# A conv, attention and FFN kernel: layer-norm parts, whole projection items and the weighing at other half units

## The edit

With 24 units an image, `V_UNITS` is (10, 11, 16, 17, 22, 23). The second half's mean goes from unit 11, e = 1 to unit 13, e = 0, and its centring to n = 1 to 3 of unit 13. `WHOLE` names the half in which a unit's whole item stands: before, units 10, 11, 16 and 17 had it in e = 0 (and unit 3 in e = 1); after, 10, 16 and 17 in e = 0, 11, 13 and 3 in e = 1. The steps of 1/std are spread: eps and the first turn in units 16 and 17, the power at the start of 17 and 18, the turn back at n = 5 of 17 and 18. `normalise`, `z_high` and `z_low` stand one at a time over more units. In odd units `stage_low` comes at n = 7, behind the inversion of the sum. In half units without an item, the weighing by values stands between score tiles 1 and 2 and that by ones between 2 and 3, no longer both behind tile 3.

```diff
             return ot if in_prologue(m) else std_turned
         V_UNITS = [FIRST + 6 * g + 4 + part for g in range(GROUPS) for part in range(2)]
-        MEAN_AT, VAR_AT = V_UNITS[0:2], V_UNITS[2:4]
+        VAR_AT = V_UNITS[2:4]
+        MEAN_AT = ((V_UNITS[0], 1), (V_UNITS[1] + 2, 0))
+        WHOLE = {V_UNITS[0]: 0, V_UNITS[1]: 1, V_UNITS[1] + 2: 1, VAR_AT[0]: 0, VAR_AT[1]: 0}
+        CENTRE_FROM = (5, 1)
         def has_wave(b, h):
             return not (isinstance(b, int) and b == n_images - 1 and h + AHEAD >= WAVES)
...
                                             start=True, stop=True, tile_position=(s * HEAD, 0))
                 last.then_inc(mx_ready, 1)
-            def weigh(b, u, e):
+            def weigh_values(b, u, e):
                 x, kh = u // 2, u % 2
                 unit_no = IU * b + u
                 g = x // 4
...
                                                 start=kt == 0, stop=False,
                                                 tile_position=(0, s * HEAD))
                 last.then_inc(pv_ready, 1)
-                pe.wait_ge(pair_ready, HG * (unit_no + 1))
+
+            def weigh_sums(b, u, e):
+                kh = u % 2
+                pe.wait_ge(pair_ready, HG * (IU * b + u + 1))
                 for s in range(HG):
                     last = nc.tensor.matmul(pv[s * HEAD:(s + 1) * HEAD, QUERIES:BANK], ones[:, :],
                                             pair[u % 2][s][:, e * QUERIES:(e + 1) * QUERIES],
...
                     part = lambda n0, n1: out_part(b - 1, u, n0, n1)
                 if u == FIRST:
                     free[id(pj)] = None
-                first_half = qkv and u in MEAN_AT + VAR_AT
-                second_half = u == KC
+                whole = 1 if u == KC else WHOLE.get(u)
                 for e in range(2):
                     scores(b, u, e, 0)
                     scores(b, u, e, 1)
+                    if load and (u, e) in MEAN_AT:
+                        mean(b + 2, MEAN_AT.index((u, e)))
                     pieces = (0, 0), (0, 0)
-                    if first_half or second_half:
-                        if e == second_half:
-                            pieces = (0, 5), (5, 9)
-                    else:
+                    if begin and whole is None:
                         pieces = ((0, 3), (3, 5)) if e == 0 else ((5, 8), (8, 9))
-                    if begin and pieces[0][1]:
+                    elif begin and e == whole:
+                        pieces = (0, 5), (5, 9)
+                    weighed = lagging(b, u, 2 - e) and (*before(b, u, 2 - e), 1 - e)
+                    if pieces[0][1]:
                         if pieces[0][0] == 0:
                             if u == FIRST:
                                 pe.wait_ge(exp_ready, FILLS * (IU * b + u) + 1)
                             begin()
                         part(*pieces[0])
-                    if load and u in MEAN_AT and e == 1:
-                        mean(b + 2, MEAN_AT.index(u))
+                    elif weighed:
+                        weigh_values(*weighed)
                     if load and u in VAR_AT and e == 1:
                         var(b + 2, VAR_AT.index(u))
                     scores(b, u, e, 2)
-                    if begin and pieces[0][1]:
+                    if pieces[0][1]:
                         part(*pieces[1])
+                    elif weighed:
+                        weigh_sums(*weighed)
                     scores(b, u, e, 3)
-                    if lagging(b, u, 2 - e):
-                        weigh(*before(b, u, 2 - e), 1 - e)
+                    if weighed and pieces[0][1]:
+                        weigh_values(*weighed)
+                        weigh_sums(*weighed)
                     if has_wave(b, 2 * u + e):
                         wave(b, 2 * u + e)
             def epilogue(b):
-                weigh(b, IU - 2, 1)
-                weigh(b, IU - 1, 0)
-                weigh(b, IU - 1, 1)
+                for u, e in ((IU - 2, 1), (IU - 1, 0), (IU - 1, 1)):
+                    weigh_values(b, u, e)
+                    weigh_sums(b, u, e)
                 for i in range(6):
                     out_project(b, i)
                     out_part(b, i, 0, 9)
...
                 dve.wait_ge(sum_inverted, INVERSE * (BLOCKS * b + x + 1))
                 nc.vector.tensor_tensor(pvs[:, 0:QUERIES], pvs[:, 0:QUERIES], inv[:, :], ALU.mult
                                         ).then_inc(att_ready, 1)
+
+            NORMALISE = ((18, 6), (19, 1), (19, 2), (20, 6), (21, 1), (22, 5))
             def prologue():
                 nc.vector.memset(top[:, :], 0.0).then_inc(const_set, 1)
...
             def unit(b, u, out_proj=True, norm=True, qkv=True, load=False):
                 def beside(n):
-                    if n == 5 and u >= FIRST and qkv:
-                        stage_low(b + 1, u - FIRST)
                     if u % 2 == 0 and n == 1 and lagging(b, u, 4):
                         attended(b, (u - 4) // 2)
-                    if load and u in MEAN_AT and n >= 5:
-                        centre(b + 2, MEAN_AT.index(u), n - 5)
-                    if load and u == VAR_AT[0] and n >= 5:
-                        invert_std(b + 2, 0, n - 5)
-                    if load and (u, n) in ((VAR_AT[1], 5), (VAR_AT[1], 7), (VAR_AT[1] + 1, 2)):
-                        invert_std(b + 2, 1, (5, 7, 2).index(n))
-                    if load and (u, n) in ((18, 3), (18, 6), (19, 1)):
-                        normalise(b + 2, 0, (3, 6, 1).index(n))
-                    if load and (u, n) in ((19, 2), (20, 6), (21, 1)):
-                        normalise(b + 2, 1, (2, 6, 1).index(n))
+                    for h in range(HALVES):
+                        k = n - CENTRE_FROM[h]
+                        if load and u == MEAN_AT[h][0] and 0 <= k < KC:
+                            centre(b + 2, h, k)
+                    if load and (u, n) in ((VAR_AT[0], 5), (VAR_AT[1], 5)):
+                        invert_std(b + 2, 0, 2 * (u - VAR_AT[0]))
                     if u % 2 and n >= 5 and lagging(b, u, 3):
                         invert_sum(b, (u - 3) // 2, n - 5)
-                    if norm and (u, n) in ((0, 6), (0, 7), (1, 1)):
-                        z_low(b + 1, 0, (6, 7, 1).index(n))
-                    if norm and (u, n) in ((1, 7), (2, 2), (2, 3)):
-                        z_low(b + 1, 1, (7, 2, 3).index(n))
+                    if n == (7 if u % 2 else 5) and u >= FIRST and qkv:
+                        stage_low(b + 1, u - FIRST)
+                    if load and (u, n) in ((VAR_AT[1], 7), (VAR_AT[1] + 1, 5)):
+                        invert_std(b + 2, 1, 2 * (u - VAR_AT[1]))
+                    if load and (u, n) in NORMALISE:
+                        normalise(b + 2, *divmod(NORMALISE.index((u, n)), KC))
+                    if norm and u < 2 * KC and n == (1 if u % 2 else 5):
+                        z_low(b + 1, u // KC, u % KC)
                 for n in range(8):
                     if n % 4 == 0 and has_wave(b, 2 * u + n // 4 - 1):
...
                         h, step = u // 2 - 6, u % 2
                         if n in (1, 5) and (step == 0 or n == 1):
                             square(b + 2, h, 2 * step + n // 5)
-                    if norm and u < 2 and n in (1, 3, 5):
-                        z_high(b + 1, u, n // 2)
-                    if qkv and u >= FIRST and n == (2 if u in MEAN_AT + VAR_AT else 6):
+                    if norm and u in (0, 2, 4) and n in (1, 5):
+                        z_high(b + 1, *divmod(u + n // 5, KC))
+                    if qkv and u >= FIRST and n == {None: 6, 0: 3, 1: 7}[WHOLE.get(u)]:
                         stage_high(b + 1, u - FIRST)
                     if u % 2 and n == 3 and lagging(b, u, 3):
                         move_pv(b, (u - 3) // 2)
...
                 for s in range(HG):
                     if load and u in (8, 9) and s == 1:
                         fold_x(b + 2, u - 8)
-                    if load and (u, s) in ((VAR_AT[0], 3), (VAR_AT[1], 3)):
-                        invert(b + 2, VAR_AT.index(u))
+                    if load and s == 0 and u - 1 in VAR_AT:
+                        invert(b + 2, VAR_AT.index(u - 1))
                     if load and 12 <= u < 16 and s == 3 - u % 2 * 2:
                         fold_square(b + 2, u // 2 - 6, 1 + u % 2)
                     if u % 2 == 0 and s == 3 and lagging(b, u, 4):
```

## The program it belongs to

```python
def _L1_attn_ref(x, Wq, Wk, Wv, Wo, bo):      # b, n, c = 8, 1024, 384; 12 heads of 32
    q = (x @ Wq.T).reshape(b, n, H, HD).transpose(0, 2, 1, 3)
    k = ...; v = ...
    scores = jnp.einsum('bhqd,bhkd->bhqk', q, k) * SCALE
    probs = jax.nn.softmax(scores, axis=-1)
    out = jnp.einsum('bhqk,bhkd->bhqd', probs, v)
    return out.transpose(0, 2, 1, 3).reshape(b, n, c) @ Wo.T + bo

t = t + _L1_attn_ref(_ln_t(t), Wq, Wk, Wv, Wo, bo)   # _ln_t: (v - mean) / sqrt(var + 1e-5) over channels
```

## Where the time went without the edit

| | us |
|---|---|
| time before, median of 3 runs | 2930.32 (2927.63 to 2931.25) |
| the profiled execution's own time | 2929.51 |
| its span | 2927.6 |
| busy in the span: TensorE / VectorE / ScalarE / GpSimd | 2624.0 / 1849.9 / 1533.7 / 1418.2 |

### Profiler output for the unedited kernel

How to read it: one execution, slowest core, us unless ns; L and a number is a source line. 1 busy time by engine, 2 the same in 40 slices (tenths; PEclk the granted TensorE clock), 3 DMA queues, 4 the chain that set the end, 5 groups by cost and what they waited for, 6 DMA issues and landing times. The chain is left out here.

```text
span 2927.6 us, 64485 instructions
## 1 busy us (share of the span) xinstructions
PE 2624.0 (90%) x23600; PEld 1287.3 (44%) x23600; DVE 1849.9 (63%) x2359; ACT 1533.7 (52%) x2602; POOL 1418.2 (48%) x1113
## 2 busy tenths in 40 slices
PE   4989756998998998998899999998679999999999
PEld 3555323444453443444444444543234444444444
DVE  6766347887887887797887887777243333333332
ACT  2333124666666665665666666666444444444443
POOL 2333054777776776777766777677511111111010
PEclk8889878999999999999999999999989999999999
DMA  4233132111212112112112112120111010101010
GB/s 153 82 117 110 67 122 84 52 31 50 77 31 95 36 36 92 39 31 96 32 42 96 30 30 74 31 73 2 40 69 43 22 44 21 43 21 43 21 43 22
DMA packets 68634, 164.41 MB, mean 56 GB/s; under 512 B 13569, under 2 KB 17470, under 8 KB 67326
## 3 DMA queue, kind: packets, MB, share of 16 engines
q1 hardware_dynamic: 68350, 160.60, 17.3%
HBM read 59.13 MB, written 37.75 MB: 33 GB/s over the span
## 5 line engine op out<-in xcount | busy, mean ns | idle before, releaser
L1372 POOL TENSOR_TENSOR b_pair<-b_ex 128x512 f32<-128x512 f32 x768 | 979.8, 1301 | 440.4 <-ACT b_ex L1244 439.2
L1244 ACT ACTIVATE b_ex<-b_st 128x512 f32<-128x512 f32 x1536 | 860.3, 597 | 463.6 <-PE b_st L913 445.7
L1079 DVE TENSOR_REDUCE b_mxp<-b_mx 128x4 f32<-128x2048 f32 x384 | 876.6, 2283 | 222.2 <-PE b_mx L929 208.2
L913 PE MATMUL b_st<-b_qst,b_kst 97*128 97x256 f16 (+1 forms) x3072 | 541.3, 280 | 58.8 <-ACT b_ex L1244 35.8
L1628 DVE TENSOR_TENSOR c_gs<-c_g,c_gs 128x512 f16<-128x512 f32 x192 | 132.7, 692 | 481.9 <-ACT c_gs L1701 481.9
L946 PE MATMUL b_pv<-b_ex,b_v 128*32 128x256 f32 x6144 | 420.7, 392 | 0.0
L1549 PE MATMUL c_hid<-c_z,c_wi 128*128 128x512 f16 x1728 | 405.3, 380 | 11.3 <-DVE c_z L1621 11.3
L1564 PE MATMUL c_acc<-c_gs,c_wo 128*128 128x512 f16 x1728 | 404.0, 379 | 0.3 <-DVE c_gs L1628 0.3
L913 PEld LDWEIGHTS b_st<-b_qst,b_kst 97*128 97x128 f16 (+1 forms) x3072 | 226.3, 98 | 367.2 <-ACT b_ex L1244 203.9
L1697 ACT ACTIVATE c_g<-c_hid,c_bias 128x512 f32<-128x512 f32 x192 | 131.3, 684 | 363.6 <-PE c_hid L1549 363.4
L1549 PEld LDWEIGHTS c_hid<-c_z,c_wi 128*128 128x128 f16 x1728 | 169.3, 98 | 227.5 <-issue 19.0
(11 more groups left out here) (169 smaller groups left out, 2758.5 us busy)
## 6 DMA issues: line engine op xcount, KB each, us to landing
a_x<-in_x SPq DMA_DIRECT2D x8, 1536.0 KB, 6.7
a_ob<-a_x SPq DMA_DIRECT2D x8, 1536.0 KB, 7.1
after_conv<-a_ob SPq DMA_DIRECT2D x24, 512.0 KB, 2.6
b_xl<-after_conv SPq DMA_DIRECT2D x8, 1536.0 KB, 7.3
b_qst<-b_staged0q SPq DMA_DIRECT2D x192, 64.0 KB, 2.0
b_kst<-b_staged0k SPq DMA_DIRECT2D x192, 64.0 KB, 2.0
b_v<-b_vstaged SPq DMA_DIRECT2D x24, 512.0 KB, 3.0
b_xr<-after_conv SPq DMA_DIRECT2D x8, 1536.0 KB, 6.6
```

What stands on the lines that cost most here:

```text
L913: last = nc.tensor.matmul(st[n % NST][:, j * QUERIES:(j + 1) * QUERIES], kst[g][0:depth, s, kt * P:(kt + 1) * P], qst[g][0:depth, s, q0:q0 ...
L1079: nc.vector.reduce_max(mxp[x % 2][:, w // 2, :, w % 2], mx[:, :, :], AX_X).then_inc(mx_taken, 1)
L1244: nc.scalar.activation(ex[u % 2][e][s][:, :], st[n % NST][:, :], ACT.Exp, scale=SCALE).then_inc(exp_ready, 1)
L1372: nc.gpsimd.tensor_tensor(pair[u % 2][s][:, :], ex[u % 2][0][s][:, :], ex[u % 2][1][s][:, :], ALU.add).then_inc(pair_ready, 1)
```

## A guess before measuring

TensorE was taken to bound the attention stage, where the change acts. Sum: 2930 - 21 - 24.5 - 6 + 10.5 = about 2889 us, rounded up to 2892 for stalls that only move; range 2860 to 2928.

## On the chip

Change in run time: -2.7%.

The changed kernel takes 2851.59 us (median of 4 runs, 2846.98 to 2854.3) against 2930.78 us before on the same chip: 0.9728 of the time, 95% interval 0.9711 to 0.9745. It is faster by 79.2 us; 38 us were forecast.

A forecast was written before the change was run, and what follows sets the result against it.

The forecast's parts named there:

- The direction: Whole kernel: faster than before, chance 0.80; within 0.2% 0.08, slower 0.12.
- the two places: Attention stage, around units 16 and 17 and in units 1 to 3: 3.5 us a turn expected back in each.
- TensorE bounds the stage and the gain comes from its idle time and the clock around it: Attention stage: TensorE busy 191.98 of 208.3 us a turn, so gain can come from 16.3 us idle and the clock.
- One z subtraction a unit returns 3.5 us a turn, 24.5 us in all: Units 1 to 3: two subtractions in a row take 3.45 us ahead of a reduction; one a unit returns 3.5 us, seven turns.
- About 6 us of clock over all turns: Clock around TensorE's idle time in the attention stage: about 6 us gained, beside the 21 and 24.5 us.
- The turn back a unit later returns 3.5 us in six turns, 21 us: Units 16 and 17: VectorE waits 4.09 us on GpSimd's power; turning back a unit later returns 3.5 us a turn.
- Whole items in second halves and the later low part cost 1.5 us a turn, 10.5 us in all: Units 11 and 13, and odd units' low part: late staging leaves the next projection's bank taken; 1.5 us a turn lost.
- Weighing between score tiles gives nothing: Weighing between score tiles: moves no work, and TensorE shows almost no wait in the last image; given no gain.

## Looking back

### Why the gain was twice the forecast

The forecast was 2892 us, in 2860 to 2928, and 2851.59 us were measured. The direction and the two places were right; the sum was not.

- **TensorE bounds the stage and the gain comes from its idle time and the clock around it: held.** In one turn the time from wave to wave changed in two places, by 7.1 us in units 1 to 3 and 3.9 us in units 16 to 19; the others are as long as before within 0.15 us, or within 0.1 us in their sum (units 10 to 13), most of them 3.65 to 3.83 us with TensorE waiting for nothing.
- **One z subtraction a unit returns 3.5 us a turn, 24.5 us in all: this step failed, and it is the main cause of the measured outcome.** With the z parts alone put back into units 0 to 2, the changed kernel took 2898.1 us: they are worth 46.5 us of the 79.2. The forecast gave back only some 60% of the 5.8 us idle in that stretch and said no reason for the rest. All of it came back, 7.1 us a turn: the waits of 0.98, 0.54 and 3.67 us went, 5.2 us, and the rest is mainly the slow half unit behind them. What was missed is how the wait arises. The score maxima have one set of banks, so once TensorE waits for them, a half unit lasts as long as VectorE's chain from one reduction to the next, if that is over TensorE's 3.7 us. In unit 2 the chain (reduction, the turn of the maxima, one multiplication, two subtractions) lasted 7.39 us, and the half unit 7.39 us. What is taken from that chain is taken from the turn, and the half units that received the subtractions had room. In the kernel before, with nothing else changed, one subtraction moved away made the half unit 5.71 us and the kernel 2917.4 us, against 2929.0 us beside it; two made them 4.02 and 2899.3 us, against 2931.95 us.
- **About 6 us of clock over all turns: mis-sized.** Behind the 3.67 us wait the kernel before had one half unit of 4.8 to 5.5 us, where 3.65 us is enough at full clock. Busy time and clock of the half unit with the wait, of the one behind it, both in the third turn, and of the one behind the 2.63 us wait in unit 16:

```profile
core 0: us, PE busy (x) PEld busy (x) DVE busy (x) ACT busy (x) POOL busy (x), PEclk, DMA share, GB/s
1107.44:1114.83 7.39, 3.72 (x40) 1.71 (x41) 7.03 (x10) 3.01 (x6) 5.97 (x6) 1.00 0.18 42
1114.83:1119.99 5.16, 4.59 (x37) 1.65 (x38) 2.29 (x1) 2.27 (x4) 1.93 (x2) 0.67 0.34 123
1034.22:1039.47 5.25, 5.25 (x38) 2.31 (x38) 4.37 (x6) 2.17 (x4) 3.55 (x3) 0.67 0.00 0
```

A granted clock of 0.67 lies between the two levels of 1.2 and 2.4 GHz (0.5 and 1), so the engine ran part of the time at either. That is 1.1 to 1.9 us in every turn (some 0.5 us of it a wait for an exponential in the third), 9 us in six turns, at this one place. Behind the 2.63 us wait the half unit took 5.22 to 5.25 us in five turns and 3.65 us, at a clock of 1.00, in the other: 8 us more. These sizes are not on top of those below and above; the runs that put a part back count them in. The Trainium skill, page "TensorE: Matmul & The Clock Gate", section "HAM oscillation — how this bites in real kernels", tells of a kernel in which the engine's waits bring its half rate back, each of them anew. The trace agrees in that the clock is 1.00 throughout both stretches where the waits went; but not each wait of this size was paid for, as the turn with 3.65 us shows.
- **The turn back a unit later returns 3.5 us in six turns, 21 us: held, a little low.** With the four steps of 1/std alone put back the kernel took 2876.9 us, 25.3 us more, and VectorE's wait of 4.09 us for the power came back with two waits of TensorE, 2.02 and 3.43 us in four of six turns. The second is longer than in the kernel before (1.99 us), so 25.3 us may be somewhat more than the step is worth; between the kernels before and after, the stretch became shorter by 3.9 us in the third turn, about 23 us in six.
- **Whole items in second halves and the later low part cost 1.5 us a turn, 10.5 us in all: oversized.** With the mean and the whole items of units 11 and 13 put back the kernel took 2846.8 us, 4.8 us less, hardly outside the spread of the runs; units 10 to 13 took 25.1 us either way, and the trace has the difference ahead of the attention stage and at the loop's edge. TensorE's wait for the projection's bank behind a staging copy is 0.5 us in a turn. The later low part was not tried alone.
- **Weighing between score tiles gives nothing: wrong by 7.0 us.** Put back behind the last tile, it made the kernel 2858.6 us. The turn of the loop stayed at 197.1 us; the loss was in the first six units of the first image and behind the loop, where unit after unit has no projection and TensorE's idle time was 29.9 us in place of 13.8 us. The forecast's reading that TensorE shows almost no wait in the last image was wrong. From 1,771.5 to 2,087 us of the kernel before its matmuls wait 22.9 us for the exponentials, 19.0 us of it after 1,960 us, and behind the loop of the kernel after 3.4 us (total us, times, longest us):

```profile
PE b_st L913 <- ACT b_ex L1244: 22.9, 41, 0.7
```

```profile
PE b_st L916 <- ACT b_ex L1254: 3.4, 7, 0.5
```

The parts add up to 46.5 + 25.3 + 7.0 - 4.8 = 74.0 of the 79.2 us, or to 78.8 us if the 4.8 us are no effect. That this comes so near is partly luck, as the 25.3 us hold waits that the kernel before does not have at that size. What the low part behind the sum's inversion and the scaling at other places are worth stays open; the runs of the changed kernel alone spread over 7 us.

### What to carry to other kernels

Where one engine drains a single buffer once in each period, lay its instructions out from drain to drain and compare that sum with the other engine's work in the period, whatever the average busy share says (VectorE's stays at 168.6 us of a turn here). A period under it is free. One over it is paid in full where the other engine already waits; where the draining engine was ahead, the first excess is absorbed. In the kernel after, the reductions at 1072.23 and 1077.09 us stand 4.86 us apart, more than TensorE's work, and yet the waves go out 3.83 us apart without a wait (VectorE's timeline, then TensorE's):

```profile
1072.23 2.29 DVE L1089 TENSOR_REDUCE b_mxp<-b_mx 128x4 f32<-128x2048 f32 x1 [0.17 <-PE b_mx L932]
...
1077.09 2.28 DVE L1089 TENSOR_REDUCE b_mxp<-b_mx 128x4 f32<-128x2048 f32 x1
```

```profile
1075.60 0.39 PE L932 MATMUL b_mx<-b_kst,b_qst 32*128 32x512 f16 x4
...
1079.43 0.40 PE L932 MATMUL b_mx<-b_kst,b_qst 32*128 32x512 f16 x4
```

Then side work goes one piece to a period, and a piece that waits for a third engine goes behind the next drain, not ahead of it. And do not discount the idle time of a stall without a reason. In units 1 to 3 it returned whole, with the clock behind it on top: 7.1 us a turn for 5.8 us idle. In units 16 to 19 it was less, 3.9 us for 4.6 us.

### What the runs showed of the hardware

In the kernel before with one subtraction moved to unit 3, the same wait of 1.99 us was followed by a half unit of 3.65 us at a clock of 1.00 in one turn and of 5.15 us at 0.58 in another, so two short stalls alike in the trace can differ by 1.5 us. The Trainium skill, page "TensorE: Matmul & The Clock Gate", section "What's actually happening", says that the chip's look at the engine's activity runs on by itself and is not tied to the kernel's start; that fits, though no run here isolates it. The low part's subtraction, the same 128 x 512 instruction, took from 0.65 to 1.77 us in the kernel before and 1.42 us in the median after, against 1.72 before; what sets its length was not tried. Smaller VectorE steps vary as well: the four 8 x 32 steps that shift the maxima took 1.63 us in the kernel before and 2.84 us with the steps of 1/std put back, at the same place of the same turn.
